# Attention scores per 32-token sequence in 32-column strips of the array, instead of one 128 x 128 block per tile

## The edit

The one product of a tile becomes four, one for each sequence: 32 columns of K are the stationary operand, 32 columns of Q are moved, and the result goes to PSUM partitions 32b to 32b + 31, so each product sits in its own 32-column strip of the array. All of them write the same 32 columns of `bank_s` for a tile, so a unit's scores fill 128 columns of the bank instead of 512. The mask multiply reads those 32 columns four times over (stride 0) and multiplies with the same mask, which is zero off the diagonal blocks; `sm` is as before.

```diff
                 for t in range(TPC):
-                    mm = pe.matmul(bank_s[:, col(t)], kt[:, col(t)], qt[:, col(t)], start=True, stop=True)
+                    for b in range(P // SEQ):
+                        at = slice(t * P + b * SEQ, t * P + (b + 1) * SEQ)
+                        mm = pe.matmul(bank_s[b * SEQ:(b + 1) * SEQ, col(t, SEQ)], kt[:, at], qt[:, at],
+                                       start=True, stop=True)
                 mm.then_inc(s_done, 1)
...
             def mask_s(u, par):
                 dve.wait_ge(s_done, u + 1)
-                dve.tensor_tensor(sm[:, :].rearrange("p (t n) -> p t n", t=TPC),
-                                  bank_s[:, :].rearrange("p (t n) -> p t n", t=TPC),
-                                  mb[:, par, 0:P].unsqueeze(1).to_broadcast([P, TPC, P]),
+                dve.tensor_tensor(sm[:, :].rearrange("p (t b n) -> p t b n", t=TPC, n=SEQ),
+                                  bank_s[:, 0:P].rearrange("p (t n) -> p t n", t=TPC).unsqueeze(2)
+                                  .to_broadcast([P, TPC, P // SEQ, SEQ]),
+                                  mb[:, par, 0:P].rearrange("p (b n) -> p b n", n=SEQ).unsqueeze(1)
+                                  .to_broadcast([P, TPC, P // SEQ, SEQ]),
                                   ALU.mult).then_inc(s_masked, 1)
```

## The program it belongs to

```python
x = x + attn(cond(x))              # cond: a 32 x 32 mix of the tokens, chosen per sequence
x = x + ffn(cond2(x))              # cond2: gated FFN with low-rank adapters; ffn: binarized linear
# attn, per head, per sequence of 32 tokens
q, k, v = silu(x @ qkv_w.T)
scores = einsum("nd,md->nm", q, k) * diag_decay      # 32 x 32, zero above the diagonal
o = einsum("nm,md->nd", scores, v)
out = sigmoid(x @ gate_w.T) * rms_norm(o) @ out_w.T
```

## Where the time went without the edit

| | |
|---|---|
| time, median of 3 (lowest to highest) | 2636.84 us (2635.46 to 2637.75) |
| span of the profiled execution | 2641.8 us |
| TensorE matmul busy | 2608.0 us, 99% |
| TensorE weight load busy | 2240.1 us, 85% |
| VectorE busy | 1248.4 us, 47% |
| ScalarE busy | 643.5 us, 24% |
| share of TensorE in the chain that ended last | 96% |
| granted TensorE clock | 9 (tenths of full speed or more) in all 40 slices |
| score matmuls (line 489) | 1024 records, 134.7 us busy |

### Profiler output for the unedited kernel

How to read it: one execution, slowest core, us unless ns; L and a number is a source line. 1 busy time by engine, 2 the same in 40 slices (tenths; PEclk the granted TensorE clock), 3 DMA queues, 4 the chain that set the end, 5 groups by cost and what they waited for, 6 DMA issues and landing times.

```text
span 2641.8 us, 36152 instructions
## 1 busy us (share of the span) xinstructions
PE 2608.0 (99%) x14248; PEld 2240.1 (85%) x14248; DVE 1248.4 (47%) x1870; ACT 643.5 (24%) x1105; POOL 182.1 (7%) x185
## 2 busy tenths in 40 slices
PE   7999999999999999999999999999999999999998
PEld 6888888888888888888888888888888788888887
DVE  3444343434343534353434344444444865555558
ACT  3222222222222222222222222222222432222223
POOL 3000000000000000000000000000000441111111
PEclk9999999999999999999999999999999999999999
DMA  3010000000000000000000000001002232111122
GB/s 124 17 30 17 25 17 25 21 25 17 25 17 25 29 13 29 17 25 17 30 12 30 17 25 17 25 17 29 17 9 80 72 84 58 56 52 56 52 70 72
DMA packets 39379, 91.84 MB, mean 35 GB/s; under 512 B 6320, under 2 KB 6704, under 8 KB 38192
## 3 DMA queue, kind: packets, MB, share of 16 engines
q1 hardware_dynamic: 30384, 65.37, 8.0%
q0 software_dynamic: 8960, 25.98, 3.4%
HBM read 87.13 MB, written 4.19 MB: 35 GB/s over the span
## 4 chain that ended last, share of the span: by engine, by line
PE 96%; DVE 3%; issue 1%; DMA 0%; ACT 0%; POOL 0%; SPq 0%; ACTq 0%; DVEq 0%
PE bank L230 28%; PE bank L229 28%; PE bank L231 28%; PE bank L489 4%; PE bank L439 4%; PE bank L414 1%; DVE acc L992 1%; PE bank L556 0%; DVE res L1133 0%; PE bank L641 0%; DVE td L1093 0%; DVE acc L985 0%; DVE res L1131 0%; DVE sq_acc L980 0%; DVE fw_lo L1041 0%
## 5 line engine op out<-in xcount | busy, mean ns | idle before, releaser
L229 PE MATMUL bank<-hx_hi,w_hi 128*128 128x512 f32 x1536 | 614.9, 400 | 0.0
L231 PE MATMUL bank<-hx_hi,w_lo 128*128 128x512 f32 x1536 | 608.5, 396 | 0.0
L230 PE MATMUL bank<-hx_lo,w_hi 128*128 128x512 f32 x1536 | 608.4, 396 | 0.0
L932 DVE TENSOR_TENSOR acc<-acc,bank 128x512 f32<-128x512 f32 x512 | 352.0, 688 | 472.8 <-PE bank L231 468.5
L918 DVE SCALAR_TENSOR_TENSOR t<-tg,bank 128x512 f32<-128x512 f32 x128 | 88.1, 688 | 646.7 <-ACT sq L704 646.7
L231 PEld LDWEIGHTS bank<-hx_hi,w_lo 128*128 128x128 f32 x1536 | 289.1, 188 | 70.7
L230 PEld LDWEIGHTS bank<-hx_lo,w_hi 128*128 128x128 f32 x1536 | 289.2, 188 | 62.2 <-issue 0.5
L229 PEld LDWEIGHTS bank<-hx_hi,w_hi 128*128 128x128 f32 x1536 | 289.4, 188 | 61.9 <-issue 0.5
L229 PE MATMUL bank<-v_hi,hx_hi 128*128 128x256 f32 x1024 | 293.6, 287 | 7.7 <-issue 7.7
L230 PE MATMUL bank<-v_lo,hx_hi 128*128 128x256 f32 x1024 | 290.5, 284 | 0.0
L231 PE MATMUL bank<-v_hi,hx_lo 128*128 128x256 f32 x1024 | 290.2, 283 | 0.0
(11 more groups left out here) (123 smaller groups left out, 3675.1 us busy)
## 6 DMA issues: line engine op xcount, KB each, us to landing
raw<-head_w_dram SPq DMA_DIRECT2D x128, 256.0 KB
fraw<-ffn_w_dram SPq DMA_DIRECT2D x33, 256.0 KB
raw_v<-v_w_dram SPq DMA_DIRECT2D x16, 512.0 KB
acc<-x_tok_dram SPq DMA_DIRECT2D x4, 1024.0 KB, 4.8
out_dram<-res SPq DMA_DIRECT2D x16, 256.0 KB, 2.0
lt<-x_t_dram SPq DMA_DIRECT2D x3, 1024.0 KB, 9.2
mb<-misc_dram POOLq DMA_DIRECT2D x32, 64.5 KB, 2.1
lraw<-b_w_dram,fidx POOLq DMA_INDIRECT x88
```

What stands on the lines that cost most here:

```text
L229: pe.matmul(dst, w_h, x_h, start=first, stop=False)
L230: pe.matmul(dst, w_h, x_l, start=False, stop=False)
L231: return pe.matmul(dst, w_l, x_h, start=False, stop=last)
L932: dve.tensor_tensor(acc[:, n, ck(c)], acc[:, n, ck(c)], bank_out[n % 2][:, :], ALU.add).then_inc(out_acc, 1)
```

## Measured

Run time went up by 0.54%.

| | before | after |
|---|---|---|
| time, median (lowest to highest) | 2636.45 us (2635.46 to 2637.75) | 2650.03 us (2649.0 to 2650.54) |
| ratio, 95% interval | | 1.0054 [1.0039, 1.0068] |
| span of the profiled execution | 2641.8 us | 2648.3 us |
| TensorE: matmuls, busy | 14248, 2608.0 us | 17320, 2583.6 us |

A forecast was written before the change was run, and what follows sets the result against it. TensorE was taken to bound the kernel. The score block, 0.89 us in 128 units, would grow by 0.30 us (+38 us) to 1.05 us (+134 us); taking little overlap and some issue cost gave 2675 us, range 2595 to 2745.

The forecast's parts named there:

- TensorE bounds the kernel, the mask is off the path: Whole kernel: TensorE is 96% of the chain; VectorE's mask multiply stays at 0.69 us and delays nothing.
- The strips take turns: Score block of each unit: 32 matmuls of 32 columns stream one after another, 32 x 27 ns = 0.85 us.
- 0.17 us each for the two changes: Score block: entering and leaving strips each expose about 168 ns of way through the array, 0.34 us together.
- the prediction's own rival: Score block: four strips run at once, block 0.55 us, saving 44 us, ending at 2593 us; chance of faster 0.30.
- +38 us to +134 us from the array and from issue: Score blocks of 128 units: +0.30 us each with both changes exposed, up to +1.05 us with slow issue.
- a pair of load and matmul needed 50 ns: Score block, guessed worst issue cost: block 1.6 us plus the changes, +1.05 us per unit, +134 us.
- slower: Whole kernel: the direction forecast as likeliest, chance 0.63, against same 0.07 and faster 0.30.

## Looking back

### Why the direction was right and the size and the reason were wrong

**The main cause.** The change made the kernel 13.6 us slower (2636.45 to 2650.03 us) because TensorE's program loop grew until its instructions no longer stayed resident, that is, until they were fetched from memory again on every turn. The queue that brings instructions moved 154 packets instead of 25. At each of the 14 returns to the top of the loop TensorE stood idle for 2.4 to 2.95 us, 36.6 us in all, and 16.9 us more went to the 1.2 GHz clock that followed nine of these stretches and to starting up again: 53.5 us. The strips themselves save 0.31 us in each of 128 units, 40.0 us. Two measurements show the cause without the strips' own work in the way. The kernel before with no strips, but with as many instructions more in the loop (K and G projected in matmuls of 256 columns instead of 512), had a stall at the same 14 returns (32.0 us idle, 154 packets) and took 2686.0 us. And a kernel with strips in half of the loop's units went from 2675.6 to 2617.2 us, its stalls gone, when one unit ahead of the loop got strips too: that is worth 0.3 us by itself, but it moved the start of the unchanged loop by 48 instructions. Where the loop stays resident, strips make the kernel faster: 2606.6 us with strips in 6 of 8 units.

**TensorE bounds the kernel, the mask is off the path: right.** The mask multiply reads its 32 columns four times over in 0.68 us, where it took 0.69. TensorE did not wait for it: a unit without V took 13.02 us before and 12.71 after, and from 100 to 2060 us TensorE's only idle time was at the returns of its loop.

**"The strips take turns", 0.85 us of streaming for the block: the first step that failed.** The prediction took the 32 score matmuls of a unit one after another at 27 ns each, and kept strips that run at the same time as its way to a faster kernel. The 32 matmuls took 0.39 us, 12 ns each. That this is the strips' overlap and not merely the short matmul was measured: the same 32 in a single strip took 1.12 us. The Trainium skill, "TensorEngine Tiling (Array Packing)", section Tiling Modes, says that different tiles load weights and multiply in parallel; the trace agrees in kind, at 1.12 / 0.39 = 2.9 times for four strips.

**0.17 us each for the two changes, from whole-array matmuls to strips and back: too high.** Entering cost 0.09 us and leaving 0.11, the latter against 0.09 that leaving the whole f32 products had cost already. The block came to 0.59 us, near the 0.55 us of the prediction's own rival, in which the strips run at the same time and 44 us are saved; 40.0 us were. The same section of the Trainium skill says that changing the tiling mode drains the array; the 0.09 us on the way in is what it can have cost here.

**"+38 us to +134 us from the array and from issue": wrong in place and size.** The prediction added 0.30 us to every unit, and 1.05 us if a pair of load and matmul needed 50 ns. At the unit the sign was the other way, -0.31 us. No run shows a pair at 50 ns: they started every 12 ns, and every 35 ns in a single strip. What 384 more instructions do to the loop was put at nothing, without a reason, and that is the step that decided the outcome: a stall of 2.4 us or more at each return, 53.5 us in all. So the forecast "slower" came true by luck, through a cost that it had not named, and 2675 us was 25 us too high.

**What decides whether the loop stays resident.** Not its length alone: a loop with 1600 matmuls and weight loads stalled and one with 1696 did not, and both changed sides when 48 instructions were taken or added ahead of them. Nor its place alone: from the same place a loop with 1408 ran without a stall and one with 1600 did not. Packets in the instruction queue are 16.4 KB (2.52 MB / 154), and a turn that stalls moves about nine (132 packets between 100 and 2000 us, 5 in the kernel before, 14 returns between). So code comes in blocks, and the explanation that fits all eight kernels is that the number of blocks that the loop touches counts. It foretold both outcomes when the start was moved; that no other mix of length and place would do the same is not shown. Three of the kernels that stall, those whose loop begins at the same place as before the change, have a second, short stall at some returns. It comes 13 matmuls behind the first, which would be the place where such a block ends.

The Trainium skill, "Runtime: NRT & Kernel Launch", section Instruction fetch mechanics, says that TensorE's instruction store holds 2048 instructions and is refilled in blocks of 256, which is 16 KiB. An estimate from that page of the Trainium skill: let the loop that stalls at 1600 begin some 26 instructions before the end of a block (the 13 matmuls and their loads). Then the three loops that ran without stalls (1408 from the same place, 1600 and 1696 from 48 instructions later) touch 7 blocks. All that stalled touch 8: 1600 and 1696 from the same place, and 1792, with and without strips, from 96 later. This comes out for anything from 0 to 74 other instructions in the loop, waits and the branch. The packets of 16.4 KB agree with it. Its remark that a taken branch to beyond the current two blocks forces a fetch does not: the kernel before jumps back over 1408 matmuls and loads 14 times, with no packet in its instruction queue between 195 and 1975 us and no idle time.

**The clock.** After an idle stretch of 2.75 us the granted clock was 0.50 for the next 2.8 us, and matmuls followed each other in 0.21 us instead of 0.12. After other stretches of about the same length it stayed at 1.00: eight units with a return took 127.17 us after 2.37 us of idle time without the fall, and 128.72 after 2.42 us with it, so the fall is worth about 1.5 us. What tells the two kinds of turn apart was not tested.

**Left open.** Whether the limit is 7 blocks, or a property of the last block that is fetched ahead, no run tells. All eight units with strips were not tried in a form that stays resident; by the turn without a return (124.55 us) it would be worth 40 us. By the estimate above 1792 matmuls and loads are exactly 7 blocks of 256, so with any wait or branch among them that loop touches 8 or more wherever it starts, and moving its start would not help. Strips in six of the eight units is the fastest form that a run shows, 29 us below the kernel before.

### What to carry to other kernels

Before adding instructions to a long unrolled loop of TensorE, look at the instruction queue and at the idle time ahead of the loop's first matmul; when packets jump from some 25 to some 150 and "issue" appears once a turn, the loop no longer stays resident, and what it costs (here 53.5 us) is a property of the loop's length and place, not of the operation that was added. Measure a change at one unit away from the turn as well as in total: here -0.31 us a unit and +13.6 us in all told two different stories. Small products that share a contraction over 128 rows pay in column strips side by side, as long as their fourfold instructions have room.

### What was unexpected of the hardware

- 32 matmuls of 32 f32 columns, over four column strips, with a weight load each: 12 ns from one to the next; in one strip 35 ns.
- Whole to strips and back cost 0.09 and 0.11 us, where the prediction had 0.17 us for each.
- Moving a loop by 48 instructions, with nothing else changed in it, was worth 58 us (2675.6 to 2617.2 us) one way and 63 us (2606.6 to 2669.8 us) the other.
- Behind nine of the 14 stalls for instructions, 2.4 to 2.95 us long, the clock fell to 1.2 GHz, which made the turn about 1.5 us longer; behind five of the same lengths it did not.
